# Moving two tiles' weighted sums from VectorE to GpSimd and reordering the last two dense layers, in one fused four-stage kernel

## The edit

GpSimd now multiplies and sums tiles 6 and 7 (`MINE` is 6) as it did tiles 8 to 15, tile 6 after tile 7's gathers are issued. VectorE has no `combine` left: group 1's maxima follow group 0's, and then come the statistics of sequence 1. GpSimd's reciprocal root of sequence 1 stands between the two halves of tile 8's gathers. In the MLP, VectorE makes chunk n - 1's last part ahead of chunk n's remainder (before: behind it), the order of the chunks is another, and the output of sequence 2 and what follows it come one chunk sooner.

```diff
-    HELD = (6, 7)
+    MINE = TILES[0] - 2
...
-        CHUNKS += [(b + 1 - layer, layer, c) for layer, c in ((0, 0), (1, 0), (0, 1), (1, 1), (0, 2), (0, 3), (1, 2), (1, 3)) if b + 1 - layer < B]
+        order = ((0, 0), (0, 1), (1, 0), (1, 1), (0, 2), (0, 3), (1, 2), (1, 3)) if b else ((1, 0), (0, 0), (1, 1), (0, 1), (1, 2), (0, 2), (0, 3), (1, 3))
+        CHUNKS += [(b + 1 - layer, layer, c) for layer, c in order if b + 1 - layer < B]
...  # GpSimd
             def sum_rows(t):
 
                 landed(t)
+                pool.wait_ge(s_wk, 4 * (t + 1))
...
+            pool.wait_ge(s_sh, NT)
             for r in range(4):
                 pool.wait_ge(stq[r], 16 * BODIES[0])
             for t in range(TILES[0]):
                 if t >= 4:
                     pool.wait_ge(comb, TOP_K * (t - 3))
                 bring(0, t, gb[:, t % 4])
+                if t == MINE + 1:
+                    sum_rows(t - 1)
                 landed(t)
-                pool.sem_inc(rows_back, 1)
+                if t < MINE:
+                    pool.sem_inc(rows_back, 1)
                 if t == TB:
                     rstd_of(2 * B)
+            sum_rows(MINE + 1)
             for r in range(4):
                 pool.wait_ge(stq[r], 16 * sum(BODIES))
-            pool.wait_ge(s_wk, 4 * NT)
-            pool.wait_ge(s_sh, NT)
-            for t in range(FIRST[1], NT):
+            bring(1, FIRST[1], back_slot(FIRST[1]), 0, FLYING)
+            rstd_of(2 * B + 1)
+            bring(1, FIRST[1], back_slot(FIRST[1]), FLYING, TOP_K)
+            for t in range(FIRST[1] + 1, NT):
                 bring(1, t, back_slot(t))
-                if t == FIRST[1]:
-                    rstd_of(2 * B + 1)
-                    continue
                 sum_rows(t - 1)
...
-                if layer and c == 2 and b >= 1:
+                if layer and c == (1 if b == B - 1 else 2) and b >= 1:
                     rstd_of(4 * B + b - 1)
...  # ScalarE, first exponentials
-                        act.wait_ge(comb, TOP_K * TILES[0])
+                        act.wait_ge(summed, TILES[0] - MINE)
...
-            act.wait_ge(comb, TOP_K * (TILES[0] - 2))
+            act.wait_ge(comb, TOP_K * MINE)
...  # VectorE
-                                v.wait_ge(summed, TB * STATS_IN[i] - FIRST[1] + TB)
+                                v.wait_ge(summed, TB * (STATS_IN[i] + 1) - MINE)
...
-            v.wait_ge(s_wk, 4 * NT)
-            for k in range(TOP_K):
-                combine(HELD, k)
-            stats(tmp, 1)
             for h in range(HG):
                 for a in range(2):
                     row_max(1, 1, h, a)
+            v.wait_ge(summed, TILES[0] - MINE)
+            stats(tmp, 1)
...
             def hidden(n):
 
                 b, layer, c = CHUNKS[n]
+                if n not in (0, FC):
+                    last_part(n - 1)
                 v.wait_ge(s_hid, n + 1)
                 if n >= FC:
                     v.wait_ge(s_fs, n - FC + 1)
                 v.tensor_tensor(rest[:, n % FC], hid[:, n % FC], (h1, h2)[layer][b % 2][:, 0, c], ALU.subtract).then_inc(s_rest, 1)
-                if n >= 1:
-                    last_part(n - 1)
...
             for n in range(FC):
                 hidden(n)
+            last_part(FC - 1)
             normalise(xt, tmp, 3 * B + 3)
             mlp_input(2)
...
-                if layer and b >= 1 and c == 2:
+                if layer and b >= 1 and c == (1 if b == B - 1 else 2):
                     add_mlp(b - 1)
-                if layer and b >= 1 and c == 3:
+                if layer and b >= 1 and c == (2 if b == B - 1 else 3):
                     normalise(xt, tmp, 4 * B + b - 1)
...  # TensorE
-                if layer and b >= 1 and c == 1:
+                if layer and b >= 1 and c == (0 if b == B - 1 else 1):
                     mlp_output(b - 1)
```

More of the change, by code:

```diff
@@ L464, in _, with bring @@
             pool.sem_inc(s_vs, 1)
-            def bring(f, t, slot):
-                for k in range(TOP_K):
+            def bring(f, t, slot, first=0, last=TOP_K):
+                for k in range(first, last):
                     if k >= FLYING or t > FIRST[1]:
@@ L984, in _ @@
             dve_pair(NPAIR, 0)
[L986 to L997, removed]
             def v_in(b, bank):
```

## The computation

```python
# mixture of experts: 64 experts, 8 per token, weights rw
expert_out = jax.vmap(lambda gw_, uw_, dw_: _mlp(x, gw_, uw_, dw_))(Wg, Wu, Wd)
routed = jnp.einsum('eth,te->th', expert_out, rw)
out = (routed + shared).reshape(B, S, H)
...
# attention: 16 heads of 8
scores = jnp.einsum('hbnd,hbmd->hbnm', k, q) * SCALE
attn = jax.nn.softmax(scores, axis=-1)
out = jnp.einsum('hbnm,hbmd->hbnd', attn, v)
...
# MLP: 128 -> 512 -> 512 -> 128, weights are +1 or -1
h = jnp.concatenate([x, -x], axis=-1)
h = s0 * _conn_dense(k0, h)
h = jax.nn.relu(h) * 2
h = s1 * _conn_dense(k1, h)
h = jax.nn.relu(h) * 2
h = s2 * _conn_dense(k2, h)
```

## The kernel as it stood

| | us |
|---|---|
| median of 3 runs | 868.56 (867.62 to 872.06) |
| the profiled execution's own time | 871.9 |
| its span in the trace | 870.2 |
| TensorE busy | 640.4 (74%) |
| VectorE busy | 496.7 (57%) |
| ScalarE busy | 365.6 (42%) |
| GpSimd busy | 373.8 (43%) |

### Its profile

One profiled execution on the slowest core, in us unless ns is written; L12 is line 12 of the kernel. 1 busy time (PEld: TensorE's weight loads), 2 busy tenths in 40 slices (PEclk: granted clock), 3 DMA queues, 4 the chain that ended last, 5 costly groups with the idle time before them and its releaser, 6 DMA issues.

```text
span 870.2 us, 12454 instructions
## 1 busy us (share of the span) xinstructions
PE 640.4 (74%) x3470; PEld 383.2 (44%) x3471; DVE 496.7 (57%) x1138; ACT 365.6 (42%) x826; POOL 373.8 (43%) x406
## 2 busy tenths in 40 slices
PE   5807700377669995779967698798898899877984
PEld 2405500266559995669846122132222333243553
DVE  4796830132235552347734966586566888267984
ACT  4103200033325652235533044475355777745641
POOL 5114677776560016630253578607741600023552
PEclk9956855587788997779987576798778999988998
DMA  6997511344435564445645323311510310000000
GB/s 224 399 314 253 186 48 51 112 133 125 117 115 147 161 175 115 117 121 148 162 123 154 99 68 99 87 29 31 143 44 16 103 58 1 2 0 1 1 25 25
DMA packets 102273, 94.23 MB, mean 108 GB/s; under 512 B 11420, under 2 KB 87292, under 8 KB 102012
## 3 DMA queue, kind: packets, MB, share of 16 engines
q1 hardware_dynamic: 94042, 76.96, 29.6%
q0 software_dynamic: 8192, 16.79, 6.6%
HBM read 46.02 MB, written 47.24 MB: 107 GB/s over the span
## 4 chain that ended last, share of the span: by engine, by line
PE 53%; DVE 15%; issue 12%; POOL 7%; DMA 5%; another core or an unknown queue 4%; ACT 3%; SPq 0%; POOLq 0%; DVEq 0%; ACTq 0%
PE ps L1277 10%; PE ps L1389 8%; PE ps L1293 7%; PE ps L1399 7%; POOL xd L456 6%; PE ps L1379 5%; PE ps L1272 4%; DVE mx L1010 4%; PE ps L1285 4%; DMA xd<-xt,idx 3%; PE ps L1530 3%; DVE st L722 2%; ACT big L640 1%; DVE xt L733 1%
## 5 line engine op out<-in xcount | busy, mean ns | idle before, releaser
L1010 DVE TENSOR_REDUCE mx<-ps 128x2 f32<-128x1024 f32 x128 | 151.5, 1218 | 76.5 <-PE ps L1379 60.6
L640 ACT ACTIVATE big<-ps 128x512 f32<-128x512 f32 x256 | 141.0, 596 | 85.4 <-PE ps L1389 53.8
L456 POOL DMA_INDIRECT xd<-xt,idx x128 | 127.2, 994 | 82.6 <-issue 63.2
L1277 PE MATMUL ps<-arena,xbT 128*128 x512 | 116.6, 357 | 21.8 <-DVE xbT L924 15.0
L924 DVE COPY xbT<-ps 128x256 f32<-128x256 f32 x128 | 54.0, 422 | 129.8 <-issue 55.2
L471 POOL DMA_INDIRECT big<-od,idx x80 | 77.4, 968 | 112.3 <-DMA od<-big 62.8
L583 ACT ACTIVATE sg<-ps 128x176 f32<-128x176 f32 x128 | 40.6, 317 | 173.6 <-PE ps L1277 78.1
L1389 PE MATMUL ps<-arena 75*128 75x512 bf16 (+1 forms) x256 | 95.4, 426 | 22.7 <-ACT big L640 15.5
L1272 PE MATMUL ps<-idf,big 128*128 128x128 f32 x256 | 56.2, 305 | 64.6 <-DMA big<-xd 59.5
L1293 PE MATMUL ps<-arena,hmT 96*128 x512 | 92.1, 308 | 15.0 <-issue 8.8
L1277 PEld LDWEIGHTS ps<-arena,xbT 128*128 128x128 f32 x512 | 91.3, 221 | 26.2 <-issue 26.1
(11 more groups left out here) (212 smaller groups left out, 862.7 us busy)
## 6 DMA issues: line engine op xcount, KB each, us to landing
xd<-zeros SPq DMA_DIRECT2D x2, 8192.0 KB, 24.9
big<-xd SPq DMA_DIRECT2D x64, 256.0 KB
od<-big SPq DMA_DIRECT2D x64, 256.0 KB
arena<-scr SPq DMA_DIRECT2D x96, 96.0 KB
arena<-w_gu SPq DMA_DIRECT2D x1, 5632.0 KB
scr<-places SPq DMA_DIRECT2D x8, 384.0 KB
arena<-w_d SPq DMA_DIRECT2D x1, 2816.0 KB
xd<-xt,idx POOLq DMA_INDIRECT x128
```

Source lines behind the costliest of these rows:

```text
L456: pool.indirect_dma_start(out=xd[f], out_offset=bass.IndirectOffsetOnAxis(ap=idx[:, t, k:k + 1], axis=0), in_=xt[:, t], in_offset=None).th ...
L640: act.activation(ering[:, HG * (mt % 2) + h], ps[:, 4 + h % 2, :], ACT.Exp, scale=SCALE).then_inc(exp_ready, 1)
L1010: v.tensor_reduce(mx[:, k, TB * h + 2 * a:TB * h + 2 * a + 2], ps[:, 2 * a:2 * a + 2, :], AX_X, ALU.max).then_inc(s1_free, 1)
L1277: ins = pe.matmul(ps[:, 2 + (u - 1) % 2, I2 * a:I2 * a + I2], xbT[:, (u - 1) % 2, a], wgu_s[:, bass.ds(expert(2 * (u - 1) + a), 1), :].rea ...
```

## Timing with the edit

The kernel now needs 0.66% more time.

Over 29 executions each on one chip, the kernel before took 868.23 us (median) and the changed kernel 874.63 us. The ratio is 1.0066, 95% interval 1.0043 to 1.0089: it is slower by about 5.7 us, outside the predicted range. The ratios in this document leave out the executions of the slower state that the chip shows at times, so they are not exactly the quotients of the medians. So the two spans stand the other way round than the medians, and the traces are read stage by stage.

A forecast was written before the change was run, and what follows sets the result against it. VectorE was taken to bound the attention's start, with TensorE waiting, and TensorE to wait in the MLP. Gains of 5, 1.5, 1 and 2.5 us make 10 us, less 2 us: 860.5 us predicted, between 855.5 and 866.5.

The forecast's parts named there:

- the 10 us of gains: Whole kernel: 5 us in the attention, 1.5 us at chunk 3, 1 us and 2.5 us at the end.
- the attention's 5 us: Start of the attention: the gain counted from group 1's maxima starting sooner, 5 us.
- the sooner output's 3.5 us: End of the MLP: 1 us back at sequence 2's output and about 2.5 us at the last chunk.
- The series of remainder, cast and last part: MLP: about 2.0 us a chunk, 16 us for eight, against TensorE's 13.11 us; 2 us taken back from the gains.
- the strongest way to the other side: VectorE bounds three MLP stages, 4 us each; attention's gain lost in later gathers; about 873 us. Slower: chance 0.05.
- Chunk 3's last part: MLP: made at once it comes about 2.4 us sooner, less three matmuls, cutting TensorE's 3.49 us wait: 1.5 us gained.
- Sequence 2's output one chunk sooner: MLP's end: 1 us back of the output's 2.03 us wait; last chunk's remainder and last part sooner, about 2.5 us.
- Group 1's maxima were to start 5.6 us sooner: Start of the attention: they start at 490.2 instead of 495.8, as GpSimd takes over two sums: 5.6 us.
- The path was therefore to lose 5 us: Start of the attention: VectorE's path loses 5.6 us, counted as 5 us because the statistics still stand behind the maxima.

## Afterwards

### Why the prediction was wrong

The forecast was 860.5 us, faster by 8 us; measured was a ratio of 1.0066 (1.0043 to 1.0089), slower by 5.7 us. **The main cause is the MLP's half: VectorE's remainder, GpSimd's cast and VectorE's last part in series, at 2.01 us a chunk instead of 1.62 us, become the bound, and the MLP takes 92.4 us instead of 86.5.** The MLP's half alone (last part ahead of the next remainder, new order of the chunks, sooner output of sequence 2) was slower by 0.93% (0.52 to 1.35%, some 8 us), with an MLP of 92.2 us in its trace. With the last part alone put back behind the next remainder, the changed kernel fell from 1.0114 to 0.9999 of the kernel before, and its MLP to 86.9 us. So the loss appears when the MLP's half is put in alone, and goes when this one placement is undone. That accounts for the slowdown. Even with it undone the kernel was no faster than before, so most of the 10 us of gains that the forecast added up did not come: the attention's 5 us and the sooner output's 3.5 us were not there, as told below.

*The series of remainder, cast and last part was to cost 2 us: the step that made the kernel slower.* The cycle of 2.0 us was forecast from three durations and measured at 2.01; the 2 us that were taken for it had no working. Its price, read between the changed kernel and the one with this placement undone, is 5.5 us in the MLP's traces (92.4 and 86.9), and 10 us with an uncertainty of some 5 us in their times. Two things were missing. The series of eight chunks, 16 us, was set against 13.11 us of TensorE, but the 48 matmuls of a sequence's output, 2.84 us, belong to the same stage, so TensorE needed about 16 us as well. And VectorE's load of today was not looked at: a chunk took 1.62 us where nothing else stood between, and VectorE was busy for 17.75 of the 20 us from 800 to 820. Between the outputs of sequences 0 and 1, eight chunks took 16.18 us before, 17.55 us in the changed kernel and 16.18 us again with the placement undone. Not every chunk paid the 0.39 us: of the 31 steps from one remainder to the next, 6 were of 1.62 us before, the others shorter or longer, and 21 were of 2.0 us after. TensorE's waits for VectorE rose from 11.9 to 16.7 us. The forecast did name, as the strongest way to the other side, that VectorE might bound the three full stages at 4 us each and that the attention's gain might be lost; both happened, the first at a smaller price, and slower had been given a chance of 0.05.

*Why the old order was 1.62 us.* In the old order GpSimd's cast ran beside VectorE's operations, but they did not run at full speed together: a remainder beside a cast took 1.09 us, alone 0.68; a cast beside VectorE 1.01 us, alone 0.61. A last part that had begun 0.14 us ahead of the cast kept its 0.68 us. In the Trainium skill, "SBUF — State Buffer", section "SBUF: two separate sides", VectorE with two SBUF inputs and a GpSimd operation that reads SBUF share a pair of ports, and whichever starts first holds it for its whole instruction; the trace agrees, as the cast was 0.4 us longer behind the last part, and the remainder 0.4 us longer behind the cast. In series VectorE idles 0.71 us a chunk for the cast; in the old order the remainder is some 0.4 us longer instead. The cycles differ by 2.01 - 1.62 = 0.39 us, about half of the 0.71 us that the overlap seems to save, and that half was needed.

*Chunk 3's last part was to come sooner and give 1.5 us: borne out by itself, and lost in the series.* TensorE's wait of 3.49 us became 0.54. With the last part of the other chunks put back, the MLP up to sequence 0's output took 27.2 us instead of 29.7, a gain of 2.5 us; the new order of the chunks acts there too and was not separated. In the changed kernel that stretch took 30.2 us, since the three chunks ahead of chunk 3 stood in series as well.

*Sequence 2's output one chunk sooner was to give 1 us there and 2.5 us at the last chunk: the first wrong in sign, the second in size.* The output waited 5.9 us instead of 2.0, for VectorE came to it late. Even with the last part behind, it waited 4.6 us: one chunk sooner, the output finds its last part not made. From sequence 1's output to the end of the span that kernel took 43.5 us and the kernel before 40.7; up to 0.8 us of the difference lie in sequence 2's output itself, whose matmuls took 5.28 and 4.47 us. At the very end, from the last chunk's matmuls to the end of the span, the changed kernel took 13.9 us and the kernel before 14.5: 0.6 us, not 2.5, since the last remainder still stood behind the normalisation.

*Group 1's maxima were to start 5.6 us sooner: right.* They came 5.4 us sooner, and GpSimd's two sums ended 1.7 us ahead of the gather that they could have delayed.

*The path was therefore to lose 5 us: wrong.* The attention's half alone (the sums on GpSimd, group 1's maxima ahead, tile 8's gathers in two halves) measured 1.0037 of the kernel before (0.9995 to 1.0079), no gain. Of the 5.3 us lead at group 2's first maximum, none was left at its seventh, which came 46.4 us behind group 0's first, 46.0 before. In between, VectorE waited 7.0 us on what the profile calls another core or an unknown queue, and ScalarE and TensorE had waits of 4 us. Such waits stood there before too (6.2 us for VectorE), a little later, and the forecast left them out of the path. They go with GpSimd's indirect gathers: with tile 8's gathers issued in one piece, so that all ended 5 us sooner, the seventh maximum came at 43.0 us; with the second half and all behind it held back to 32 us, at 37.7 us, and a wait of 5.2 us then stood among the moved gathers. The change had itself put twelve gathers later, as GpSimd's reciprocal root between tile 8's halves waits for statistics that now stand behind group 1's maxima: GpSimd idled 15.5 us there. What is waited for is not named by any row. The Trainium skill, "Runtime: NRT & Kernel Launch", section "Instruction fetch mechanics", says that each engine's sequencer fetches its code over a DMA queue of its own in blocks of 16 KiB; the page of the profile lists an instruction queue with 19 packets and 0.31 MB, which agrees with that size, and in the kernel before a second one with 20 packets and 0.16 MB, some 8 KB each. That these waits are for code, behind the gathers' packets, is argued and not shown.

*What stays open.* Neither move of the gathers made the kernel faster (0.9990, within 0.9952 to 1.0027, and 1.0067), as group 4 started 106.9 and 112.8 us behind group 0's first maximum, where it was 104.0 before. TensorE's clock may have a part in it, which was not isolated: from group 2 to group 4 TensorE was busy for 63.9 us before, at a granted clock of 0.82, and for 69.7 to 71.3 us in five of the six traces with the new attention, at 0.73 to 0.76, with the same matmuls. In the sixth the clock was 0.85 and TensorE busy for 62.7 us, and the stretch was still 3.9 us longer than before (78.5 and 74.6). So the waits alone took most of the lead in that execution. How much of the rest the lower clock explains, and why it is lower there, is not known. In the times the change's two halves add up to about what was measured together on that chip (1.0037 and 1.0093; 1.0114), but whether the attention's half costs anything is within the noise.

### What to carry to other kernels

When a change puts a hand-over between engines in series, compare the new cycle with the cycle that the trace shows today, and both with everything that the bounding engine has to do in the same stage. Here the engine behind the bound was already busy for 89% of a full stage, and 0.39 us more a chunk was enough to make its chain the bound. Work that VectorE and GpSimd do at once may slow both, and its overlap can still be worth more than series. Moving a consumer ahead gains nothing when its last input is made no sooner. A lead counts only where it is still there several waits later: look whether the stretch behind it holds waits that do not come from the program's own semaphores, and book the gain only after them.

### What the runs showed of the hardware

A VectorE remainder and a GpSimd cast on SBUF, each begun while the other engine held an operation, took 1.09 and 1.01 us, alone 0.68 and 0.61; a last part of VectorE that had begun ahead of the cast kept its 0.68 us. Handing over from VectorE to GpSimd and back cost 0.10 us beyond the cast. In this unrolled code VectorE waited 3.6 to 9.9 us at a stretch on what no row names while indirect gathers were issued, and the place of the waits moved with the gathers. Groups 4 to 12 took 129.9 us in one execution of the changed kernel and 133.7 us in another, with the same work, at granted clocks of 0.93 and 0.91, and 133.9 and 137.1 us in two executions with the attention of before: one pair of traces can be off by 3 to 4 us in such a stage.
